# Per-head projections and causal self-attention in one block, row-score groups interleaved with the stack tiles, two stack tiles written out by VectorE

## The chip, the cores and the metric

The kernel runs on one core of one Trainium2 chip. The metric is the device time of one execution in microseconds. PE is TensorE (PEld its weight loads), DVE is VectorE, ACT is ScalarE, POOL is GpSimd, SP is the engine that issues the transfers used here.

## The reference, cut to what matters

The program is a small network of four parts, each a cross-attention and a feed-forward part, on 2 batches of 512 tokens of width 128. Five times it computes causal self-attention with 16 heads of width 8: once in the dense path of the first part ("layer L0" here), and once in each of the four decoder layers of the third part ("like layers" here, since they are alike). In a like layer queries and keys are also rotated:

```python
h = rmsnorm(x, n1[l])
qkv = h @ Wqkv[l].T + bqkv[l]
q, k, v = jnp.split(qkv, 3, axis=-1)
q = apply_rope(split_heads(q, H), cos, sin)
k = apply_rope(split_heads(k, H), cos, sin)
v = split_heads(v, H)
o = merge_heads(sdpa(q, k, v, causal_bias)) @ Wo[l].T + bo[l]
x = x + o
```

`sdpa` is the product of queries and keys, scaled, with the causal mask, then the softmax over keys and the product with v. The kernel subtracts each row's maximum before the exponential.

## The kernel before, in words

Each stage is a function that records instructions for several engines. The order of an engine's instructions is the order in which the code is written; between engines there are semaphores. Stages stand in blocks. A block ends with a meeting of all engines (the branches of L87 in the traces): no engine goes into the next block before all have come to the end of this one. `core.joined()` puts several stages into one block, and there an engine goes from one stage to the next without a meeting. Semaphores of a block are zeroed in the next one.

Three stages matter.

**`project_heads` (L859).** There are four jobs t = 0 to 3: queries and keys of batch 0, then of batch 1. For each job PE makes the product (L905, in a like layer also the one for the rotation, L907). In a like layer DVE rotates it (L987, L989). ACT rounds it to f16, `high` (L962), and DVE makes the rest in f16, `low` (L995). Then PE spreads the 16 heads over the partitions: 4 "stack tiles" for each job, 16 in all, n = 0 to 15, each of two 128x512 f16 matmuls (L923, L924) into PSUM bank n % 2. So tile n waits until tile n - 2 is written out. ACT writes them out (L949); in layer L0 DVE writes out tiles 1, 3, 5 and 7 (L947). After the first eight tiles PE makes v for all tokens (L914), which ACT writes out at the end (L977).

With the stack tiles of unit 0 (four heads of one batch are a unit, and there are 8) PE begins the row maxima of unit 0: 8 "row-score groups" g = 0 to 7, each 2 score matmuls of 128, 512, 384 or 256 columns (L839) and 8 small mask matmuls (L845) into two PSUM banks. DVE takes the maximum of each group (L855), of 256, 1024, 768 or 512 elements a partition. Group g waits for the maximum of group g - 2. Two groups follow each second tile from n = 9 on. `spin` (L338) is a dummy matmul of 128x512 f16 that nobody reads: one ahead of each stack tile from n = 8 on and two ahead of each group from g = 2 on, 20 in a call.

**`self_attention` (L1022)**, a block of its own. PE begins with 2 dummies, makes the first two groups of unit 1, adds the maxima to the queries of unit 0 (`join_maxima`, L1097 and L1099), 4 dummies, and goes on to the scores (L1119), with one dummy ahead of each in unit 0. ACT writes out the joined tile (L1206) and makes the exponentials (L1219). For unit u the later groups of unit u + 1 are laid between its scores.

**`attention_output` (L1264)** multiplies by the output weights. In a like layer it begins with the bias (L1272) and stands at the head of a block with cross-attention, feed-forward and the next layer's `project_heads`.

## Time and profile before

| what | us |
|---|---|
| median of 3 runs | 1503.79 (1503.32 to 1507.02) |
| the profiled execution | 1503.34 |
| its span | 1501.4 |
| mean granted clock of PE | 0.973 |
| busy PE, DVE, ACT, POOL | 1346.4, 906.2, 718.1, 156.4 |

The span reaches from the first to the last instruction; 1.9 us of the execution lie around it. A row of the timeline gives the start, the time until the end of the group, the engine, the line, the operation with its output and inputs, how often, and in brackets how long the engine had been idle and who ended that. When the same operation follows itself, the duration of the group is the time from the first start to the last end; ends of matmuls overlap the next starts.

### The profile page before, as it was taken

Reading aid. Unit: us, or ns where it says so; the run is one execution under the profiler, and the core shown is the slowest. Engines: PE = TensorE matmul, PEld = TensorE weight load, DVE = VectorE, ACT = ScalarE, POOL = GpSimd, SP = SyncE. Lnnn points to the kernel's source line nnn. Section 1 sums busy time; section 2 is a strip of 40 time slices with the busy share of each in tenths; the row PEclk is TensorE's granted clock in tenths of the full one; section 3 lists DMA queues with packets and bytes.
Section 4 is the critical chain, followed back from the end, with each engine's and each line's share of the span. In section 5 each row is a group of like instructions: output and inputs, shape, how many; then the busy total and the mean of one; then the engine's idle time right before and its main releaser. Section 6 shows DMA issues by size and latency. Waiting matters only on the chain. (4 is left out here: it accounts for less than half of the span.)

```text
span 1501.4 us, 27658 instructions
## 1 busy us (share of the span) xinstructions
PE 1346.4 (90%) x11015; PEld 815.9 (54%) x11015; DVE 906.2 (60%) x2240; ACT 718.1 (48%) x1572; POOL 156.4 (10%) x216
## 2 busy tenths in 40 slices
PE   5799898889999888998999799988598999997998
PEld 4444464556545454455544554545245677774776
DVE  4568465754568555866577655854643677775333
ACT  2458322222258554865468446844242566663111
POOL 1212100100003120222013201211000000000000
PEclk9999999999999999999999999999898999998999
DMA  3100000200000000000000000001101100000000
GB/s 114 76 10 3 0 1 1 85 20 1 1 22 3 1 20 11 14 2 8 13 24 2 1 20 22 3 1 45 46 12 41 75 2 1 1 2 1 1 0 15
DMA packets 5455, 27.02 MB, mean 18 GB/s; under 512 B 656, under 2 KB 3024, under 8 KB 4560
## 3 DMA queue, kind: packets, MB, share of 16 engines
q1 hardware_dynamic: 5328, 25.26, 4.6%
q8 instruction: 88, 1.44, 0.4%
q14 instruction: 39, 0.32, 0.1%
HBM read 24.73 MB, written 0.52 MB: 17 GB/s over the span
## 5 line engine op out<-in xcount | busy, mean ns | idle before, releaser
L855 DVE TENSOR_REDUCE minus_max<-ps 128x2 f16<-128x1024 f32 (+2 forms) x320 | 252.3, 826 | 90.2 <-PE ps L845 89.6
L1219 ACT ACTIVATE scratch<-ps 128x512 f32<-128x512 f32 (+1 forms) x480 | 231.5, 537 | 59.0 <-PE ps L1119 52.6
L1381 PEld LDWEIGHTS ps<-weights,hidden 128*128 128x128 f32 x1216 | 144.8, 193 | 28.9 <-issue 24.0
L1193 POOL TENSOR_SCALAR_AFFINE_SELECT scratch<-scratch 128x512 f32<-128x512 f32 x160 | 99.6, 634 | 581.5 <-ACT scratch L1219 581.5
L1381 PE MATMUL ps<-weights,hidden 128*128 128x128 f32 x1216 | 145.3, 276 | 3.9 <-DVE hidden L1448 3.9
L1119 PE MATMUL ps<-stacks 32*128 32x512 f16 (+3 forms) x640 | 141.7, 301 | 0.2
L338 PE MATMUL ps<-pick 128*128 128x512 f16 x390 | 116.9, 394 | 21.4 <-PEq L87 10.0
L1133 PE MATMUL ps<-scratch,stacks 128*32 128x256 f32 (+2 forms) x1600 | 123.7, 390 | 0.0
L1448 DVE TENSOR_TENSOR hidden<-hidden,ps 128x512 f32<-128x512 f32 x88 | 60.3, 687 | 98.0 <-ACT hidden L1421 97.6
L1421 ACT ACTIVATE hidden<-ps 128x512 f32<-128x512 f32 x88 | 52.5, 596 | 135.3 <-PE ps L1360 135.3
L1119 PEld LDWEIGHTS ps<-stacks 32*128 32x128 f16 x640 | 44.9, 92 | 100.1 <-ACT scratch L1219 48.3
L839 PE MATMUL ps<-stacks 32*128 32x128 f16 (+3 forms) x640 | 97.0, 305 | 0.8
L845 PEld LDWEIGHTS ps<-row_masks 32*128 32x128 bf16 x2560 | 88.4, 93 | 16.0
L1359 PE MATMUL ps<-x_t,weights 128*128 128x512 f32 x176 | 92.6, 608 | 4.9 <-DVE hidden L1448 4.0
L845 PE MATMUL ps<-row_masks 32*128 32x128 bf16 (+3 forms) x2560 | 95.3, 194 | 0.0
L1360 PE MATMUL ps<-x_t,weights 128*128 128x512 f32 x176 | 91.7, 603 | 0.0
L814 POOL TENSOR_TENSOR scratch<-scratch,row_rsum 128x512 f32<-128x512 f32 x48 | 50.3, 1047 | 287.4 <-DVE row_rsum L796 287.4
L949 ACT ACTIVATE stacks<-ps,consts 128x512 f16<-128x512 f32 x76 | 49.7, 687 | 47.9 <-PE ps L924 47.4
L338 PEld LDWEIGHTS ps<-pick 128*128 128x128 f16 x390 | 34.4, 100 | 67.7 <-issue 25.2
L1920 PE MATMUL ps<-x_t,scratch 128*128 128x512 f32 x128 | 68.8, 622 | 0.0
L1475 DVE SCALAR_TENSOR_TENSOR x<-ps,comb,x 128x128 f32<-128x128 f32 x128 | 36.0, 345 | 52.4 <-PE ps L1381 52.4
L1937 PE MATMUL ps<-scratch 128*128 128x128 f32 x512 | 67.5, 275 | 0.0
(297 smaller groups left out, 2303.3 us busy)
## 6 DMA issues: line engine op xcount, KB each, us to landing
weights<-in_l3f SPq DMA_DIRECT2D x1, 4184.0 KB, 12.3
weights<-in_l1f SPq DMA_DIRECT2D x1, 3076.0 KB, 10.2
weights<-in_l2b SPq DMA_DIRECT2D x4, 768.5 KB, 4.3
weights<-in_l2a SPq DMA_DIRECT2D x4, 707.5 KB, 4.1
weights<-in_l0f SPq DMA_DIRECT2D x1, 2756.0 KB, 9.3
weights<-in_l3x SPq DMA_DIRECT2D x1, 2126.0 KB, 8.9
weights<-in_l0x SPq DMA_DIRECT2D x1, 2114.0 KB, 10.7
weights<-in_l2f SPq DMA_DIRECT2D x1, 1616.5 KB, 6.6
```

Of the source, the lines that this page charges most:

```text
L338: core.nc.tensor.matmul(core.ps[:, SPIN_BANK, :] if bank is None else bank, left, right, start=True, stop=True)
L839: nc.tensor.matmul(banks[:, k, 0:(i + 1) * P], core.q_stack[head_rows(j), c, b * S + i * P:b * S + (i + 1) * P], core.k_stack[head_rows(j) ...
L845: last = nc.tensor.matmul(banks[:, k, i * P + HROWS * r:(i + 1) * P], core.row_masks[head_rows(j), 0, r, :], core.row_masks[head_rows(j), ...
L855: return core.nc.vector.tensor_reduce(core.minus_max[:, u % 2, i, first:first + HROWS + 1:HROWS], banks[:, :, 0:(i + 1) * P], AX.X, ALU.ma ...
L1119: last = nc.tensor.matmul(ring_bank(place_of_tile(n))[:, col:col + w], core.k_stack[head_rows(j), c, b * S + kt * P:b * S + (kt + 1) * P], ...
L1133: last = nc.tensor.matmul(ps[head_rows(j), 7, lo:hi], core.v_ones[:, b * NTB + kt, HPC * c + j, :], core.head_probs[:, (u % 2) * HPC + j, ...
L1193: nc.gpsimd.affine_select(diagonal, diagonal, pattern=[[0, HPC], [1, P]], compare_op=ALU.is_ge, fill=0.0, base=0, channel_multiplier=-1).t ...
L1219: nc.scalar.activation(core.head_probs[:, (u % 2) * HPC + k % HPC, at:at + w], ring_bank(place_of_tile(n))[:, 0:w], ACT.Exp, scale=float(H ...
L1359: nc.tensor.matmul(ps[:, 2 * (n % 2), :], gate[:, e * n_chunks + c, :], half, start=True, stop=True)
L1360: nc.tensor.matmul(ps[:, 2 * (n % 2) + 1, :], up[:, e * n_chunks + c, :], half, start=True, stop=True).then_inc(gate_ready, 1)
L1381: last = nc.tensor.matmul(ps[:, 4 + h % 2, i * P:(i + 1) * P], core.hidden[:, h % 2, c, i * P:(i + 1) * P], down[:, e * n_chunks + c, :], ...
L1920: nc.tensor.matmul(ps[:, t % 2, :], core.u3[:, (t // NTB) % 2, i * P:(i + 1) * P], x_t[:, b * S:(b + 1) * S], start=True, stop=True).then_ ...
```

## The change

- `self_attention` has no block of its own any more. In layer L0 it stands in the block of cross-attention and `project_heads`; the four like layers stand in one block with all that is between them. Nine block ends are gone. Semaphores can be used again in a block, since a stage counts on from where the last call of its name stopped (`Signal`).
- What the meetings gave is now waited for by name: PE waits for the written-out tiles of a unit before its first group (`unit_in`), for the first maxima and v before the first `join_maxima`, and before `attention_output` for the last results (`done`). SP issues the load of the next weights after the first 8 maxima.
- In `project_heads` the fourth job's product comes after tile 1. Group g comes right behind tile n = g + 6, one for each tile, where two came behind each second tile from n = 9. All 20 dummies go, and so do the 2 at the head of `self_attention`.
- DVE takes the maximum of group 0 ahead of `low` of the fourth job. In layer L0 it writes out tiles 1 and 3 behind `low` of the second job, and 5 and 7 behind that of the third. In the like layers DVE writes out tiles 11 and 14, behind the maxima of groups 4 and 7.
- ACT writes out v behind tiles 10 and 12.
- The first `join_maxima` comes between the two first groups of unit 1.

The rest of the diff replaces `wait_ge(signal, n)` by `wait_ge(*signal.at(n))` and the like, and gives each stage a name.

```diff
+class Signal:
...
+    def at(self, n):
+        assert not self.closed
+        return self.sem, self.base + n
...
+    def again(self):
+        self.closed = True
+        return Signal(self.sem, self.base + self.count)
...
+    first_group = NC + 2
+    SHARED = {1: (1, 3), 2: (5, 7)}
+    LENT = {2 * NC + 3: 4, 3 * NC + 2: 7}
...
-            return n % 2 == 1 and not turned and n < 2 * NC
+            return n in LENT if turned else n % 2 == 1 and n < 2 * NC
...
+            for t in range(3):
+                project(t)
...
-                    if t >= 2:
-                        spin(core, 1, stack_bank(n))
...
-                    if t >= 2 and c % 2 == 1:
-                        for g in ((t - 2) * NC + c - 1, (t - 2) * NC + c):
-                            if g == 0:
-                                emptied(pe, 0)
-                                emptied(pe, first_key_stack)
-                            elif g == 1:
-                                pe.wait_ge(low_ready, 4)
-                            else:
-                                pe.wait_ge(max_ready, g - 1)
-                            if g >= 2:
-                                for k in range(2):
-                                    spin(core, 1, row_banks(g)[:, k, :])
-                            row_scores(core, 0, g, row_banks(g)).then_inc(rows_ready, 1)
+                                     stop=True).then_inc(*stacked.up(1))
+                    if n == 1:
+                        project(3)
+                    g = n - first_group
+                    if 0 <= g < GROUPS:
+                        if g == 0:
+                            heads.unit_in(pe, 0)
+                        elif g == 1:
+                            pe.wait_ge(*low_ready.at(4))
+                        else:
+                            pe.wait_ge(*max_ready.at(g - 1))
+                        row_scores(core, 0, g, row_banks(g)).then_inc(*rows_ready.up(1))
...
-            act.wait_ge(v_ready, 1)
-            for b in range(B):
-                nc.scalar.activation(core.v_ones[:, b * NTB:(b + 1) * NTB, :, 0:HD],
-                                     ps[:, 4 + b, :].rearrange("p (n h d) -> p n h d", n=NTB, h=H), ACT.Copy).then_inc(v_out, 1)
+                if n in (3 * NC - 2, 3 * NC):
+                    b = (n - 3 * NC + 2) // 2
+                    act.wait_ge(*v_ready.at(1))
+                    nc.scalar.activation(core.v_ones[:, b * NTB:(b + 1) * NTB, :, 0:HD],
+                                         ps[:, 4 + b, :].rearrange("p (n h d) -> p n h d", n=NTB, h=H), ACT.Copy).then_inc(*v_out.up(1))
...
-            for t in range(3):
-                if turned:
+            for t in range(len(jobs)):
+                if turned and t + 1 < len(jobs):
                     rotate(t + 1)
+                if t == len(jobs) - 1:
+                    dve.wait_ge(*rows_ready.at(1))
+                    row_maxima(core, 0, 0, row_banks(0)).then_inc(*max_ready.up(1))
                 low(t)
-            for n in range(2 * NC):
-                if by_vector(n):
-                    evacuate(dve, n)
-            low(3)
-            for n in range(2 * NC, len(jobs) * NC):
-                g = n - 2 * NC
-                if by_vector(n):
-                    evacuate(dve, n)
-                dve.wait_ge(rows_ready, g + 1)
-                row_maxima(core, 0, g, row_banks(g)).then_inc(max_ready, 1)
-
-
-def self_attention(core, extra=None, fold=None):
+                for n in SHARED.get(t, ()):
+                    if by_vector(n):
+                        evacuate(dve, n)
+            for g in range(1, GROUPS):
+                dve.wait_ge(*rows_ready.at(g + 1))
+                row_maxima(core, 0, g, row_banks(g)).then_inc(*max_ready.up(1))
+                for n in LENT:
+                    if by_vector(n) and LENT[n] == g:
+                        evacuate(dve, n)
+    return heads
...
+class Heads:
+
+
+    def __init__(self, emptied, product, v_out, max_ready):
+        self.emptied, self.product, self.v_out, self.max_ready = emptied, product, v_out, max_ready
+
+    def unit_in(self, engine, u):
+
+        b, c = u // NC, u % NC
+        for i in range(2):
+            self.emptied(engine, (2 * b + i) * NC + c)
+
+    def values_in(self, engine):
+        engine.wait_ge(*self.v_out.at(B))
+
+    def first_maxima_in(self, engine, n=GROUPS):
+        engine.wait_ge(*self.max_ready.at(n))
+
...
+            heads.first_maxima_in(sp)
+            load.start(sp)
...
-            return ps[:, 2 * (n % 2):2 * (n % 2) + 2, :]
+            return ps[:, 2 * ((n + 1) % 2):2 * ((n + 1) % 2) + 2, :]
...
                 n = group(u, g)
+                if g == 0:
+                    heads.unit_in(pe, u)
+                if n == 0:
+                    heads.first_maxima_in(pe, GROUPS - 1)
+                if n == 1:
+                    heads.emptied(pe, 2 * B * NC - 2)
+                    heads.emptied(pe, 2 * B * NC - 1)
...
-
-            spin(core, 2, ring_bank(0))
+                last.then_inc(*raw_turned.up(1))
+
             maxima(1, 0)
+            heads.first_maxima_in(pe)
+            heads.values_in(pe)
+            join_maxima(0)
             maxima(1, 1)
-            join_maxima(0)
             spin(core, 4, ring_bank(1))
...
+        def done(engine):
+            engine.wait_ge(*attended_ready.at(UNITS))
+            engine.wait_ge(*exp_ready.at(TILES * UNITS))
+            if fold is not None:
+                engine.wait_ge(*evacuated.at(2))
+    return done
...
+            if before is not None:
+                before(pe)
...
-            project_heads(core, x_t, w["wq"], w["wk"], w["wv"], before=between, load=load_dense)
-        l1x = Fields(core.weights_1, "l1x")
-        self_attention(core, extra=loader(l1x, ins["l1x"]))
+            heads = project_heads(core, x_t, w["wq"], w["wk"], w["wv"], before=between, load=load_dense)
+            self_attention(core, heads, load_l1x)
         with core.joined():
...
-            self_attention(core, extra=loader(l2b, ins["l2b"][layer]),
-                           fold=ContextFold(core, core.ctx_t, w["wk_cross"], w["wv_cross"], w["wq_cross"], w["wo_cross"]))
-            last = layer == L2_LAYERS - 1
-            with core.joined():
-                load_next = Load(core, l2f, ins["l2f"]) if last else Load(core, l2a, ins["l2a"][layer + 1])
-                second = Norm(core, z, "rms", 1e-6, w["n2"], banks=(7, 3))
-                third = Norm(core, z, "rms", 1e-6, l2b["n3"], squares=range(NT - 1), scalars=(5, 7))
-                attention_output(core, w["wo_t"], z, w["bo"], w["bv"], after=second)
+            for layer in range(L2_LAYERS):
+                last = layer == L2_LAYERS - 1
+                load_b = Load("load_b", core, l2b, ins["l2b"][layer])
+                attended = self_attention(core, heads, load_b, ContextFold(core, core.ctx_t, w["wk_cross"], w["wv_cross"],
+                                                                          w["wq_cross"], w["wo_cross"]))
+                second = Norm("norm_a", core, z, "rms", 1e-6, w["n2"], banks=(7, 3))
+                third = Norm("norm_b", core, z, "rms", 1e-6, l2b["n3"], squares=range(NT - 1), scalars=(5, 7), load=load_b)
+                attention_output(core, w["wo_t"], z, w["bo"], w["bv"], before=attended, after=second)
                 cross_attention(core, x_t, z, "mask", before=second, after=third)
-                after = None if last else Norm(core, z, "rms", 1e-6, w["n1"], load=load_next)
+                load_a = Load("load_a", core, l2f, ins["l2f"]) if last else Load("load_a", core, l2a, ins["l2a"][layer + 1])
+                after = None if last else Norm("norm_a", core, z, "rms", 1e-6, w["n1"], load=load_a)
                 feed_forward(core, x_t, 1, 4, l2b.tiled("wg"), l2b.tiled("wu"), l2b.tiled("wd"), z, add=True,
-                             before=third, after=after, load=load_next)
```

PE in the second like layer where tiles and groups meet (L338 are dummies; L863 and L869 are L839 and L845 of before). Before, tiles 14 and 15 and the head of group 6:

```order
L338 MATMUL ps<-pick 128x512
L923 MATMUL ps<-scratch,pick 128x512
L924 MATMUL ps<-scratch,pick 128x512
L338 MATMUL ps<-pick 128x512
L923 MATMUL ps<-scratch,pick 128x512
L924 MATMUL ps<-scratch,pick 128x512
L338 MATMUL ps<-pick 128x512 x2
L839 MATMUL ps<-stacks 128x384 x2
L845 MATMUL ps<-row_masks 128x128 x2
```

In the change, tile 8 behind v with group 2, and tile 9:

```order
L953 MATMUL ps<-scratch,pick 128x512
L954 MATMUL ps<-scratch,pick 128x512
L863 MATMUL ps<-stacks 128x512 x2
L869 MATMUL ps<-row_masks 128x128 x2
L869 MATMUL ps<-row_masks 128x96 x2
L869 MATMUL ps<-row_masks 128x64 x2
L869 MATMUL ps<-row_masks 128x32 x2
L953 MATMUL ps<-scratch,pick 128x512
L954 MATMUL ps<-scratch,pick 128x512
```

Each tile brings one group, and no dummy stands between.

PE at the seam of projections and attention. Before, from the last mask matmul to the first scores:

```order
L845 MATMUL ps<-row_masks 128x32 x2
L87 UNCONDITIONAL_BRANCH
L1074 UNCONDITIONAL_BRANCH
L338 MATMUL ps<-pick 128x512 x2
L839 MATMUL ps<-stacks 128x128 x2
...
L1097 MATMUL ps<-stacks,ident_half 128x512
L1099 MATMUL ps<-ident_half,minus_max 128x128 x4
L338 MATMUL ps<-pick 128x512 x5
L1119 MATMUL ps<-stacks 128x512
```

In the change:

```order
L869 MATMUL ps<-row_masks 128x32 x2
L953 MATMUL ps<-scratch,pick 128x512
L954 MATMUL ps<-scratch,pick 128x512
L953 MATMUL ps<-scratch,pick 128x512
L954 MATMUL ps<-scratch,pick 128x512
L1126 UNCONDITIONAL_BRANCH
L863 MATMUL ps<-stacks 128x128 x2
...
L1156 MATMUL ps<-stacks,ident_half 128x512
L1158 MATMUL ps<-ident_half,minus_max 128x128 x4
L863 MATMUL ps<-stacks 128x128 x2
...
L362 MATMUL ps<-pick 128x512 x5
L1178 MATMUL ps<-stacks 128x512
```

The block's end (L87) and two dummies are gone, and the joined maxima stand ahead of the second group of unit 1. The branch at L1126 is the one into the stage's code, as L1074 was before.

DVE in the same layer, from the last job but one. Before:

```order
L987 SCALAR_TENSOR_TENSOR scratch<-ps,weights,tables 128x512 x2
L989 TENSOR_TENSOR scratch<-scratch 128x512
L995 TENSOR_TENSOR scratch<-scratch 128x512
L987 SCALAR_TENSOR_TENSOR scratch<-ps,weights,tables 128x512 x2
L989 TENSOR_TENSOR scratch<-scratch 128x512
L995 TENSOR_TENSOR scratch<-scratch 128x512 x2
L855 TENSOR_REDUCE minus_max<-ps 128x2 x8
L87 UNCONDITIONAL_BRANCH
L1225 UNCONDITIONAL_BRANCH
L855 TENSOR_REDUCE minus_max<-ps 128x2 x16
```

In the change (L1016 to L1024 are L987 to L995, L879 is L855, L975 is the writing out of a tile):

```order
L1016 SCALAR_TENSOR_TENSOR scratch<-ps,weights,tables 128x512 x2
L1018 TENSOR_TENSOR scratch<-scratch 128x512
L1024 TENSOR_TENSOR scratch<-scratch 128x512
L1016 SCALAR_TENSOR_TENSOR scratch<-ps,weights,tables 128x512 x2
L1018 TENSOR_TENSOR scratch<-scratch 128x512
L1024 TENSOR_TENSOR scratch<-scratch 128x512
L879 TENSOR_REDUCE minus_max<-ps 128x2
L1024 TENSOR_TENSOR scratch<-scratch 128x512
L879 TENSOR_REDUCE minus_max<-ps 128x2 x4
L975 TENSOR_SCALAR stacks<-ps,consts 128x512
L879 TENSOR_REDUCE minus_max<-ps 128x2 x3
L975 TENSOR_SCALAR stacks<-ps,consts 128x512
```

One maximum has moved ahead of the last `low`, and two tiles are written out among the maxima.

## Rows read from the trace of the kernel before

**Rows 1.** The page of the whole run, busy time of each engine.

```profile
PE 1346.4 (90%) x11015; PEld 815.9 (54%) x11015; DVE 906.2 (60%) x2240; ACT 718.1 (48%) x1572; POOL 156.4 (10%) x216
```

**Rows 2.** Timeline of PE, second like layer: start us, us, group, [idle before it].

```profile
574.76 1.12 PE L905 MATMUL ps<-x_t,weights 128*128 128x512 f32 x2 [0.84 <-ACT x_t L287]
...
578.29 0.38 PE L923 MATMUL ps<-scratch,pick 128*128 128x512 f16 x1
...
583.75 1.95 PE L914 MATMUL ps<-weights,x_t 128*128 128x128 f32 x16
585.53 0.38 PE L338 MATMUL ps<-pick 128*128 128x512 f16 x1
...
589.14 0.39 PE L839 MATMUL ps<-stacks 32*128 32x512 f16 x2
...
589.60 0.60 PE L338 MATMUL ps<-pick 128*128 128x512 f16 x2
...
598.09 0.59 PE L338 MATMUL ps<-pick 128*128 128x512 f16 x2 [1.14 <-PEq L87]
...
598.99 0.39 PE L1097 MATMUL ps<-stacks,ident_half 128*128 128x512 f16 x1
...
600.62 0.38 PE L1119 MATMUL ps<-stacks 32*128 32x512 f16 x1
```

**Rows 3.** Timeline of ACT, the same stretch.

```profile
578.93 2.65 ACT L949 ACTIVATE stacks<-ps,consts 128x512 f16<-128x512 f32 x4 [2.68 <-PE ps L924]
```

**Rows 4.** Timeline of DVE, the same stretch.

```profile
578.17 0.69 DVE L995 TENSOR_TENSOR scratch<-scratch 128x512 f16<-128x512 f32 x1
...
583.80 0.69 DVE L995 TENSOR_TENSOR scratch<-scratch 128x512 f16<-128x512 f32 x1 [0.98 <-ACT scratch L962]
587.34 0.76 DVE L855 TENSOR_REDUCE minus_max<-ps 128x2 f16<-128x256 f32 x2 [2.85 <-PE ps L845]
589.71 2.10 DVE L855 TENSOR_REDUCE minus_max<-ps 128x2 f16<-128x1024 f32 x2 [1.61 <-PE ps L845]
592.96 1.83 DVE L855 TENSOR_REDUCE minus_max<-ps 128x2 f16<-128x1024 f32 x2 [1.15 <-PE ps L845]
596.09 1.59 DVE L855 TENSOR_REDUCE minus_max<-ps 128x2 f16<-128x768 f32 x2 [1.31 <-PE ps L845]
```

**Rows 5.** Timeline of PE, layer L0, the same work.

```profile
68.01 3.68 PE L905 MATMUL ps<-x_t,weights 128*128 128x512 f32 x4 [0.69 <-ACT x_t L287]
71.50 0.40 PE L923 MATMUL ps<-scratch,pick 128*128 128x512 f16 x1
...
76.16 0.39 PE L923 MATMUL ps<-scratch,pick 128*128 128x512 f16 x1 [2.65 <-DVE stacks L947]
...
77.61 0.39 PE L923 MATMUL ps<-scratch,pick 128*128 128x512 f16 x1 [0.42 <-DVE stacks L947]
...
96.37 0.38 PE L1119 MATMUL ps<-stacks 32*128 32x512 f16 x1
```

**Rows 6.** Timeline of DVE, layer L0, its own evacuations.

```profile
76.80 0.75 DVE L947 TENSOR_SCALAR stacks<-ps,consts 128x512 f16<-128x512 f32 x1 [0.70 <-PE ps L924]
```

**Rows 7.** Timeline of DVE at the end of the second like layer's attention.

```profile
670.77 0.29 DVE L1235 TENSOR_TENSOR hidden<-ps,head_rsum 128x128 f32<-128x128 f32 x1
```

**Rows 8.** Timeline of PE at the same place.

```profile
671.45 0.46 PE L1272 MATMUL ps<-weights 128*128 128x128 f32 x2 [1.02 <-PEq L87]
```

**Rows 9.** Timeline of PE, first like layer, first stack tile and first scores.

```profile
417.85 0.38 PE L923 MATMUL ps<-scratch,pick 128*128 128x512 f16 x1
...
440.18 0.38 PE L1119 MATMUL ps<-stacks 32*128 32x512 f16 x1
```

**Rows 10.** Stretches: busy time of PE, PEld, DVE, ACT, POOL; then PEclk, DMA.

```profile
64.00:68.00 4.00, 2.27 (x7) 0.67 (x5) 1.83 (x11) 2.02 (x6) 0.00 (x0) 1.00 0.02 4
68.00:72.00 4.00, 3.99 (x7) 1.50 (x8) 1.29 (x2) 0.93 (x2) 0.00 (x0) 0.57 0.00 0
72.00:80.00 8.00, 4.17 (x20) 1.57 (x19) 3.15 (x5) 3.72 (x6) 0.00 (x0) 1.00 0.00 0
```

More of the change, by code:

```diff
@@ L42, in __init__ @@
         self.nc, self.ctx, self.ins, self.out = nc, ctx, ins, out
-        self.sets = [[ctx.enter_context(nc.semaphore(f"stage_{i}_signal_{j}")) for j in range(SIGNALS)]
-                     for i in range(2)]
+        self.sets = [[ctx.enter_context(nc.semaphore(f"stage_{i}_signal_{j}")) for j in range(n)]
+                     for i, n in enumerate(SIGNALS)]
         self.n_blocks = 0
@@ L99, in link @@
         count[0] += 1
-        instruction.then_inc(done, 1)
-        engine.wait_ge(done, count[0])
+        instruction.then_inc(*done.up(1))
+        engine.wait_ge(*done.at(count[0]))
     return link
@@ L646, in tensor @@
                                         core.k_spread[:, b, 64 * i:64 * i + 64], start=True, stop=True)
-        last.then_inc(self.product, 1)
+        last.then_inc(*self.product.up(1))
         for b in range(B):
@@ L882, in by_vector @@
         def by_vector(n):
-            return n % 2 == 1 and not turned and n < 2 * NC
+            return n in LENT if turned else n % 2 == 1 and n < 2 * NC
         def emptied(engine, n):
             if by_vector(n):
-                engine.wait_ge(out_by_vector, sum(by_vector(m) for m in range(n + 1)))
+                engine.wait_ge(*out_by_vector.at(sum(by_vector(m) for m in range(n + 1))))
             else:
-                engine.wait_ge(out_by_scalar, sum(not by_vector(m) for m in range(n + 1)))
+                engine.wait_ge(*out_by_scalar.at(sum(not by_vector(m) for m in range(n + 1))))
+        heads = Heads(emptied, product, v_out, max_ready)
         @block.tensor
@@ L956, in high @@
                 if turned:
[L957 removed]
+                    act.wait_ge(*whole_ready.at(t + 1))
                     source = core.rotated[:, i, half]
                 else:
[L960 removed]
+                    act.wait_ge(*product.at(t + 1))
                     source = ps[:, 2 * t, :]
[L962 removed]
+                nc.scalar.activation(core.high[:, i, half], source, ACT.Copy).then_inc(*high_ready.up(1))
             if before is not None:
@@ L1321, in feed_forward @@
 def feed_forward(core, x_t, n_experts, n_chunks, gate, up, down, acc, comb=None, b1=None, b2=None, add=False,
-                 before=None, after=None, load=None):
+                 before=None, after=None, load=None, weights=None):
     nc, ps = core.nc, core.ps
     halves = [(e, b) for e in range(n_experts) for b in range(B)]
-    with core.stage(10) as (block, (gate_ready, act_ready, hidden_ready, hidden_ready_b, output_ready, accumulated,
+    with core.stage("feed_forward", 10) as (block, (gate_ready, act_ready, hidden_ready, hidden_ready_b, output_ready, accumulated,
                                   comb_turned, comb_out, bias_ready, bias_in, *_)):
@@ L1340, in _ @@
         def _(pe):
+            if weights is not None:
+                weights.here(pe)
             if b2 is not None:
@@ L1807, in _ @@
                     if h % 4 == 3:
-                        last.then_inc(product, 1)
+                        last.then_inc(*product.up(1))
             for h in range(H3):
@@ L2441, in finish @@
 def finish(core):
-    with core.stage() as (block, (written, *_)):
+    with core.stage("finish", 1) as (block, (written, *_)):
         @block.sync
         def _(sp):
-            sp.dma_start(core.out.rearrange("(n p) d -> p n d", p=P), core.x).then_inc(written, 16)
-            sp.wait_ge(written, 16)
+            sp.dma_start(core.out.rearrange("(n p) d -> p n d", p=P), core.x).then_inc(*written.up(16))
+            sp.wait_ge(*written.at(16))
 def rows_of(v):
```

918 lines of the change are left out of this document (462 added, 456 removed).

## Prediction

> **What bounds the kernel now.** I read the page first: PE is busy for 1346.4 us of 1501.4, far ahead of the others [rows 1]. That doesn't say that PE's own work is the bound everywhere, since the dummies count as busy. So I went to the timelines of the stretch that the change rewrites, engine by engine, in the second like layer. PE begins the last two jobs' products at 574.76 and the first tile at 578.29. The first eight tiles are through when v starts at 583.75, the part with groups begins at 585.53, the attention at 598.09, the joined maxima at 598.99, and the first scores at 600.62 [rows 2]. In the first like layer it is the same: 417.85 to 440.18 is 22.33 us, as 578.29 to 600.62 is [rows 2, 9]. The reader is to see two limits. In the first eight tiles ACT is the slowest: it writes out 4 in 2.65 us, 0.66 each [rows 3], while two matmuls of a tile take 0.43 of PE (a second 512-column matmul adds 0.22 to a group: 0.60 for two against 0.38 for one [rows 2]). In the last eight PE is: DVE is idle 1.2 to 2.9 us ahead of each pair of maxima and always waits for PE's mask matmuls [rows 4]. Part of what PE does there is dummies.
>
> **A like layer, walked through.** I take durations from before and lay them in the new order.
>
> *Head.* The third job's products end at 576.5 (half of the 3.53 us from 574.76 to 578.29). `low` of the first two jobs is ready for it: the second's starts at 578.17 [rows 4], the first's one rotation earlier. Tiles 0 and 1 run 576.5 to 577.4, the last products to 579.1, and tiles 2 and 3 follow. ACT has tile 3 out at 581.0. Then it has `high` of the third job and tile 4, and of the fourth job ahead of tile 6, about as long as a tile each, and each PE tile waits for the one two before. So tile 7 starts at 583.1 against 583.3 before: the early start is eaten by ACT. I count nothing for it.
>
> *Middle.* Group 0 stands between tiles 6 and 7. DVE takes its maximum (0.76 us for two of 256 [rows 4], so 0.4), and only then `low` of the fourth job (0.69 [rows 4]), ready at 584.2. Group 1 needs it. So group 1 runs at 584.3 and v starts at 584.7, 0.9 later than now (583.75). This is a wait that the change adds; behind it on PE stand v and all tiles from 8 on. v lasts 1.78 (583.75 to 585.53), so tile 8 starts at 586.4.
>
> *Tiles 8 to 15 with groups 2 to 7.* On PE a group of 512 columns takes 0.46 (589.14 to 589.60 [rows 2]), the shorter ones down to 0.36, together 2.5, and 8 tiles 3.5: 5.9. DVE has six maxima in pairs of 2.10, 1.83 and 1.59 [rows 4], 5.5 less some 0.2 of overlapping ends, and tile 11 among them. A written-out tile of DVE takes 0.75 in layer L0 [rows 6], some 0.67 where more work follows: 5.9 too. The first maximum can start at 587.45, so the last ends at 593.4. Now this takes until 597.7 (596.09 and 1.59 [rows 4]).
>
> *Seam.* The joined maxima start at 593.6 instead of 598.99, group 1 of unit 1 at 594.2 (it waits for tile 14 from DVE and 15 from ACT, both out at 594.1), then four dummies and one, and the first scores at 595.7. That is 4.9 before 600.62. The same walk with the old order gives 600.46 where the trace has 600.62, so it is 0.16 early; I take **4.7 us a layer**. As a check by terms: 20 dummies at 0.22 are 4.3, two more 0.4, the meeting 0.4 (DVE ends at 597.68, PE starts at 598.09), together 5.1, less the 0.9 of the later v, plus the tail that now overlaps. The four dummies ahead of the first scores stay and cover ACT's 0.6 for the joined tile. DVE is through with both groups of unit 1 before the first scores, as before, so I see nothing given back in unit 0.
>
> Does DVE's help pay? Without it ACT would have 8 tiles and v in these 8 us, at 0.66 each no more than 6.4; the walk gives the same within 0.2. I count nothing.
>
> **Layer L0.** PE starts the products of the third job at 68.01 and the first tile at 71.50, at half clock [rows 5, 10]; later it waits 2.65 us for a tile of DVE [rows 5], which stands in the code behind a third `low` that waits for ACT. In the new order tiles 0 and 1 run at 69.8 to 71.5, the last product to 72.4. From there DVE sets the pace: four tiles at 0.75 [rows 6], two `low` and group 0. Tile 7 is made at 76.0 and written out at 77.4, group 1 starts at 78.4 and v at 78.8. From v's start to the first scores a like layer needs 11.1 (584.65 to 595.7), here 0.2 less without the lent tiles: 89.7 against 96.37 [rows 5]. **6.7 us.**
>
> **The other seam.** DVE ends its last work at 671.06 (670.77 and 0.29 [rows 7]) and PE starts the bias at 671.45 [rows 8]. By a semaphore PE follows DVE in 0.06 (DVE's tile ends at 77.55 [rows 6], PE's next starts at 77.61 [rows 5]). 0.34 saved, in 4 like layers **1.4 us**; layer L0 keeps this meeting.
>
> **What could cost.** PE gets two more waits a unit for units 1 to 7, 70 in all. No row prices a wait that is already met. Below is 0, since PE's queue can take it in while the array works (in the stretch read, waits stand ahead of nearly every tile, and they don't show), above is the 0.06 of a semaphore, 4.2 in all. I take 0, the nearer. The next weights are issued some 4 us earlier than now and used only in the feed-forward part.
>
> **Sum.** 4 x 4.7 + 6.7 + 1.4 = 26.9. The profiled execution had 1503.34, a span of 1501.4 and 1.9 around it; 1503.34 - 26.9 = 1476.4. The median is 0.45 higher, so 1476.9.
>
> **Rivals.**
>
> *The clock falls (0.18).* The dummies go, and PE sits idle more. Between 64 and 68 PE was busy for 2.27 of 4 us, and between 68 and 72 the granted clock was 0.57; but between 72 and 80 it was busy for 4.17 of 8 and the clock stayed at 1.00 [rows 10]. So the rows speak on both sides. The likeliest place is layer L0, where PE has three short pieces of work between 74.9 and 78.4. A fall costs (1 - 0.57) x 4 = 1.7 us of PE's time. In L0 alone: 1478.6. In each of the five stages: 26.9 - 8.6 = 18.3, 1485.5. The Trainium skill, "TensorE: Matmul & The Clock Gate", in the section on HAM oscillation, warns that PE should not be left idle for long, since the clock is halved for it. By that rule all five stages are in danger, as the dummies were the guard; the stretch from 72 to 80 doesn't agree with it so strictly, which is why it gets no more.
>
> *DVE or ACT eats more of it (0.10).* In the new order DVE's and PE's work are both 5.9 in the last eight tiles, and each group waits for the maximum two before. Each such hand-over may cost more than 0.06. If half of the gain of a stage goes, 2.4 in each like layer and 3.4 in L0, plus 1.4: 14.4, 1489.4. For it: little slack on both. Against it: the same walk hit the old order to 0.16.
>
> *More than the sum (0.07).* The first unit of attention starts on a DVE that has no backlog, and some of the 0.5 us hand-overs of tiles in the head go. 1 us more a layer: 1472.
>
> *Slower (0.03).* With no dummies the clock stays at its lower level through the whole stretch. From v to the scores PE has about 1.8 + 5.9 + 2.3 = 10 us of work, which would double. A like layer then nets a loss of 5.3, layer L0 one of 3.3, and the four seams give 1.4: 21.2 + 3.3 - 1.4 = 23.1 more, 1526.9. The gain is gone from 26.9 / 5 = 5.4 us of loss a stage, three falls in a row; the shares of PE's busy time in the new stretch, over 0.6 in most of it, speak against it.
>
> *No change (0.02).* If the scores waited for something that isn't moved, as the maxima of unit 1, the early start would be taken back. DVE was idle ahead of them, so I see no such thing.
>
> The rest, 0.60, is my sum, with 3 us to either side.
>
> **The numbers.** Predicted 1476.9. The range goes from 1471, which takes in most of the case of more, to 1486, which takes in the extra waits (1481.1) and one fall in each stage; left out are the half-eaten gain, the slow and the unchanged case and a little beyond the lower end, 0.19 in all. Faster by over 0.3% (4.5 us, which is what can be told from no change here) holds in all but the last two: 0.95, same 0.02, slower 0.03.
>
> **What would show it.** First scores in the like layers 20.9 us after the third job's products start (574.76 to 595.7), now 25.9; in L0 21.7, now 28.4. v 0.9 us later relative to the products than now. DVE's idle time ahead of its maxima in the middle under 0.3 each. The granted clock at 1.00 through the stages, and at 78 to 82 in L0 the one place where I'd look for a fall. The bias 0.1 behind DVE's last work. Wrong would be: PE waiting for DVE's maxima or for `low` of the fourth job by over 1 us more than said, a unit of attention that takes longer than now, or a granted clock of 0.5 in these stretches.

## The result, and the profile after

The median is 1477.81 us (1476.93 to 1478.94, 4 runs), that of before 1503.55 in 4 runs; the ratio is 0.9826, interval 0.9808 to 0.9843. Forecast were 1476.9 and 1471 to 1486. The profiled execution took 1476.93 with a span of 1475.2 at a mean granted clock of 0.973, as before.

The page of after, busy time of each engine, to be read against [rows 1]:

```profile
PE 1325.7 (90%) x10905; PEld 809.0 (55%) x10905; DVE 910.4 (62%) x2248; ACT 713.4 (48%) x1564; POOL 156.9 (11%) x216
```

110 dummies fewer, and PE is busy for 20.7 us less. Timeline of PE, second like layer, for [rows 2] (L934 and L936 are the products, L953 and L954 the tiles, L946 is v, L863 the score matmuls of a group, L1156 the joined maxima, L362 dummies, L1178 the scores):

```profile
566.19 1.13 PE L934 MATMUL ps<-x_t,weights 128*128 128x512 f32 x2 [0.84 <-ACT x_t L311]
...
572.05 0.38 PE L953 MATMUL ps<-scratch,pick 128*128 128x512 f16 x1 [0.44 <-ACT stacks L977]
...
575.67 0.23 PE L863 MATMUL ps<-stacks 32*128 32x128 f16 x2 [0.58 <-DVE scratch L1024]
...
575.97 2.05 PE L946 MATMUL ps<-weights,x_t 128*128 128x128 f32 x16
577.86 0.38 PE L953 MATMUL ps<-scratch,pick 128*128 128x512 f16 x1
...
582.90 0.39 PE L953 MATMUL ps<-scratch,pick 128*128 128x512 f16 x1 [0.17 <-DVE stacks L975]
...
585.13 0.39 PE L1156 MATMUL ps<-stacks,ident_half 128*128 128x512 f16 x1
...
586.07 1.25 PE L362 MATMUL ps<-pick 128*128 128x512 f16 x5
587.26 0.38 PE L1178 MATMUL ps<-stacks 32*128 32x512 f16 x1
```

I count from the third job's products, here 566.19, in [rows 2] 574.76. v starts at 9.78 (before 8.99), the joined maxima at 18.94 (24.23), the first scores at 21.07 (25.86). **4.79 us** are gained. The other like layers agree to 0.01. PE waits once for `low` of the fourth job (L1024), and between tile 8 and the joined maxima only 0.17. DVE in the same stretch, for [rows 4]:

```profile
574.59 0.43 DVE L879 TENSOR_REDUCE minus_max<-ps 128x2 f16<-128x256 f32 x1 [0.86 <-PE ps L869]
574.93 0.68 DVE L1024 TENSOR_TENSOR scratch<-scratch 128x512 f16<-128x512 f32 x1
...
578.96 3.23 DVE L879 TENSOR_REDUCE minus_max<-ps 128x2 f16<-128x1024 f32 x3 [2.45 <-PE ps L869]
582.10 0.74 DVE L975 TENSOR_SCALAR stacks<-ps,consts 128x512 f16<-128x512 f32 x1
582.76 2.15 DVE L879 TENSOR_REDUCE minus_max<-ps 128x2 f16<-128x512 f32 x3
584.82 0.74 DVE L975 TENSOR_SCALAR stacks<-ps,consts 128x512 f16<-128x512 f32 x1
```

From 578.96 to the joined maxima it doesn't wait: of the idle 1.2 to 2.9 us ahead of each pair of [rows 4] only one is left, the 2.45 ahead of group 2, in which PE makes v. PE in layer L0, for [rows 5]:

```profile
66.74 1.55 PE L934 MATMUL ps<-x_t,weights 128*128 128x512 f32 x2 [0.69 <-ACT x_t L311]
...
77.17 0.23 PE L863 MATMUL ps<-stacks 32*128 32x128 f16 x2 [1.77 <-DVE scratch L1024]
...
77.47 3.68 PE L946 MATMUL ps<-weights,x_t 128*128 128x128 f32 x16
...
90.25 0.38 PE L1178 MATMUL ps<-stacks 32*128 32x512 f16 x1
```

and the granted clock there, for [rows 10]:

```profile
72.00:76.00 4.00, 2.61 (x19) 0.75 (x18) 2.75 (x4) 2.78 (x5) 0.00 (x0) 1.00 0.00 0
76.00:77.50 1.50, 0.33 (x11) 0.29 (x11) 1.11 (x3) 0.00 (x0) 0.00 (x0) 1.00 0.00 0
77.50:81.00 3.50, 3.50 (x21) 3.46 (x18) 0.43 (x1) 0.00 (x0) 0.00 (x0) 0.51 0.00 0
```

The first scores come at 23.51, before at 28.36: 4.85 gained. v takes 3.68 instead of the 1.95 of [rows 2], since the clock is at its lower level (0.51, 1.2 GHz) from 77.5 to 81. It was also low over the products, 67.3 to 70.7, as it was in the kernel before from 68.1 to 71.5, so the two lengths can be compared. At the end of attention DVE and then PE, for [rows 7, 8]:

```profile
657.41 0.29 DVE L1295 TENSOR_TENSOR hidden<-ps,head_rsum 128x128 f32<-128x128 f32 x1
```

```profile
657.75 0.49 PE L1341 MATMUL ps<-weights 128*128 128x128 f32 x2 [0.68 <-DVE hidden L1295]
```

PE is 0.05 behind DVE, where it was 0.39: 0.34 saved at the bias. Of this 0.30 reaches the product with the output weights: in the first like layer after is 9.08 ahead of before at the first scores and 9.38 ahead there.

### The profile page after: what moved, and what is told of

It reads as the page before. It is cut to its first block and busy times, and to the rows that moved or that the text cites. A ratio compares the mean times of both kernels' runs of the same rounds, so it can differ in the third digit from the quotient of the medians.

```text
span 1475.2 us, 27360 instructions
## 1 busy us (share of the span) xinstructions
PE 1325.7 (90%) x10905; PEld 809.0 (55%) x10905; DVE 910.4 (62%) x2248; ACT 713.4 (48%) x1564; POOL 156.9 (11%) x216
## 3 DMA queue, kind: packets, MB, share of 16 engines
q8 instruction: 87, 1.43, 0.4%
## 5 line engine op out<-in xcount | busy, mean ns | idle before, releaser
L879 DVE TENSOR_REDUCE minus_max<-ps 128x2 f16<-128x1024 f32 (+2 forms) x320 | 252.6, 826 | 70.8 <-PE ps L869 70.5
L1178 PE MATMUL ps<-stacks 32*128 32x512 f16 (+3 forms) x640 | 141.8, 301 | 0.2
L863 PE MATMUL ps<-stacks 32*128 32x128 f16 (+3 forms) x640 | 98.5, 304 | 5.0 <-DVE scratch L1024 4.1
L1178 PEld LDWEIGHTS ps<-stacks 32*128 32x128 f16 x640 | 44.9, 92 | 101.0 <-ACT scratch L1279 48.4
L869 PEld LDWEIGHTS ps<-row_masks 32*128 32x128 bf16 x2560 | 90.2, 93 | 16.0
L869 PE MATMUL ps<-row_masks 32*128 32x128 bf16 (+3 forms) x2560 | 97.7, 194 | 0.0
L362 PE MATMUL ps<-pick 128*128 128x512 f16 x280 | 78.4, 388 | 15.9 <-PEq L111 4.3
L742 PE MATMUL ps<-hidden,scratch 128*128 128x128 f32 x384 | 53.4, 282 | 13.8 <-ACT scratch L779 13.8
L2148 DVE TENSOR_REDUCE scratch<-ps 128x1 f32<-128x512 f32 x64 | 44.3, 692 | 33.4 <-PE ps L1991 33.4
## 6 DMA issues: line engine op xcount, KB each, us to landing
weights<-in_l1f SPq DMA_DIRECT2D x1, 3076.0 KB, 10.2
```

Of the source, the lines that this page charges most:

```text
L362: core.nc.tensor.matmul(core.ps[:, SPIN_BANK, :] if bank is None else bank, left, right, start=True, stop=True)
L863: nc.tensor.matmul(banks[:, k, 0:(i + 1) * P], core.q_stack[head_rows(j), c, b * S + i * P:b * S + (i + 1) * P], core.k_stack[head_rows(j) ...
L869: last = nc.tensor.matmul(banks[:, k, i * P + HROWS * r:(i + 1) * P], core.row_masks[head_rows(j), 0, r, :], core.row_masks[head_rows(j), ...
L879: return core.nc.vector.tensor_reduce(core.minus_max[:, u % 2, i, first:first + HROWS + 1:HROWS], banks[:, :, 0:(i + 1) * P], AX.X, ALU.ma ...
L1178: last = nc.tensor.matmul(ring_bank(place_of_tile(n))[:, col:col + w], core.k_stack[head_rows(j), c, b * S + kt * P:b * S + (kt + 1) * P], ...
```

## The experiments

Lengths are counted from the third job's products to the first scores, in the like layers / in L0. Before has 25.86 / 28.36, the change 21.07 / 23.51. Medians of before beside these runs were 1507.22 (the two with dummies, meetings back, ACT alone), 1506.13 (v early, warm L0, one dummy, the three together) and 1506.11 (old order, lean); single runs of before went from 1501.22 to 1511.21. The change itself wasn't run beside them: its 1477.81 stands beside a before of 1503.55, about 0.2% lower. A stage of the traces repeats to 0.01 where the clock doesn't fall in it, so I read the stages first. Where the clock fell in a stage, I say so.

**Dummies out.** In the kernel before, the 20 dummies of `project_heads` are gone and nothing else.

```diff
-                    if t >= 2:
-                        spin(core, 1, stack_bank(n))
...
-                            if g >= 2:
-                                for k in range(2):
-                                    spin(core, 1, row_banks(g)[:, k, :])
```

> The kernel before with one edit: the 20 dummy matmuls of project_heads are gone (order, blocks and everything else as before). Theory 1, the walk of the prediction: in the last eight tiles PE is the limit and the dummies are its work on the path. Walking the old order without them gives the first scores 3.2 us earlier in each of the five stages, 16.3 in all: 1503.5 - 16.3 = 1487.2. Theory 2, the order is what gains: dummies only fill time in which PE would wait for DVE's maxima anyway; then at most 1 us a stage, 1498 or more. Theory 3, the clock: without dummies it falls to half in each stage, which takes 1.7 us a stage back: 1495.8.

Measured: 1487.45, ratio 0.9868 (0.9841 to 0.9895); 22.33 / 25.18. So 3.53 of the 4.79 come from this edit alone. PE, second like layer, at the seam:

```profile
584.41 0.30 PE L845 MATMUL ps<-row_masks 32*128 32x128 bf16 x8
586.37 0.59 PE L338 MATMUL ps<-pick 128*128 128x512 f16 x2 [1.66 <-PEq L87]
```

Now the last two maxima lie bare behind PE's last mask matmuls: 1.66 of idle time, 1.14 in [rows 2]. In the first like layer the clock fell at the meeting (0.50 from 428 to 432), and that stage took 24.42. This fall is absent in before, where the dummies stand; from the products to the bias the layer took 2.7 more than the other three. In L0 the clock fell a second time, from 76.2 to 79.6, over the tiles ahead of v.

**Dummies back.** The change with its 20 dummies ahead of tiles and groups again.

```diff
+                    if t >= 2:
+                        spin(core, 1, stack_bank(n))
...
+                        if g >= 2:
+                            for k in range(2):
+                                spin(core, 1, row_banks(g)[:, k, :])
```

> The changed kernel with the 20 dummies of project_heads put back at the same places (one ahead of each tile from 8 on, two ahead of each group from 2 on), in the new order and in one block. Theory 1: the walk gives the first scores 3.4 us later in a like layer and 3.6 in layer L0, 17.4 in all, less 1.7 if the clock then doesn't fall in L0: 1477.8 + 15.7 = 1493.5. Theory 2, the order gains: the interleaved order keeps most of its gain and the dummies lie in waits: at most 1 us a stage, under 1483.

Measured: 1503.19, ratio 0.9969 (0.9946 to 0.9992); 25.07 / 27.61. The dummies cost 4.00 in the new order, and nine block ends, the interleaving and DVE's help together give 0.79 while they stand. My 1493.5 was wrong: 4 x 4.00 + 4.10 = 20.1 above 1477.8 is 1497.9. The rest lies outside these stages. Part of it is falls of the clock: in this trace it is low for 6.8 us after the attention of each of the four like layers, in the change's for 6.8 and 3.4 us after the first two.

**Meetings back.** The change with a block of its own for attention: two meetings a layer, no waits by name.

```diff
+        with core.joined():
+            self_attention(core, Met(), Load("load_b", core, l1x, ins["l1x"]))
...
+            with core.joined():
+                self_attention(core, Met(), Load("load_b", core, l2b, ins["l2b"][layer]),
...
+            with core.joined():
                 second = Norm("norm_a", core, z, "rms", 1e-6, w["n2"], banks=(7, 3))
```

> The changed kernel with self_attention in a block of its own again, so that the nine meetings of all engines are back; the waits by name that the meetings make needless are gone, order and dummies as in the change. Theory 1: the walk gives the first scores 1.2 us later in each of five stages, and 0.34 at four other seams: 7.2 in all, 1485.0. Theory 2, a meeting costs only its 0.4: 9 x 0.4 = 3.6, 1481.4. Theory 3, it costs all the idle time that the trace puts on it, 5 x 1.14 + 4 x 1.02 = 9.8: 1487.6.

Measured: 1484.70, ratio 0.985 (0.9825 to 0.9874); 22.14 / 24.40. PE and ACT, second like layer:

```profile
587.00 0.38 PE L954 MATMUL ps<-scratch,pick 128*128 128x512 f16 x1
587.41 0.69 ACT L977 ACTIVATE stacks<-ps,consts 128x512 f16<-128x512 f32 x1 [0.70 <-PE ps L954]
588.46 0.23 PE L863 MATMUL ps<-stacks 32*128 32x128 f16 x2 [1.09 <-PEq L111]
```

The meeting costs 1.07 in a like layer. Most of it isn't its own length: PE ends at 587.38, ACT is through with its last tile at 588.10, 0.72 later, and PE goes on 0.36 behind that. In the change the group of unit 1 runs while ACT writes out that tile. L0 isn't to be compared: the clock stayed up over its products and was low from 76.8 to 83.7.

**Old order in the one block.** The change with products, groups and `low` in the order of before, all like tiles on ACT, no dummies in `project_heads`. In L0 DVE writes out its four tiles at the places of the change.

```diff
-            for t in range(3):
+            for t in range(4):
                 project(t)
...
-                    g = n - first_group
-                    if 0 <= g < GROUPS:
+                    pair = (n - 2 * NC - 1, n - 2 * NC) if t >= 2 and c % 2 == 1 else ()
+                    for g in pair:
...
-                if t == len(jobs) - 1:
-                    dve.wait_ge(*rows_ready.at(1))
-                    row_maxima(core, 0, 0, row_banks(0)).then_inc(*max_ready.up(1))
```

> The changed kernel with the old order put back in the one block, still without dummies: all four products ahead of the tiles, groups in pairs behind each second tile from 9 on, the last low ahead of all maxima, all like tiles written out by ACT. Theory 1 (the gain is the dummies and the meeting, and the interleaved order is worth little): v 9.0 us after the third job's products and the first scores 21.3 to 21.5 in a like layer (20.92 with the new order and the same tiles on ACT), in L0 24.2 if the clock stays up; time 1480 to 1482. Theory 2 (the interleaving is what took the waits between groups away): 23.5 in a like layer, time 1488.

Measured: 1479.43, ratio 0.9824 (0.9788 to 0.986); 21.50 / 21.24. PE in the second like layer:

```profile
581.26 0.28 PE L863 MATMUL ps<-stacks 32*128 32x256 f16 x2 [0.32 <-DVE minus_max L879]
...
584.22 0.23 PE L863 MATMUL ps<-stacks 32*128 32x128 f16 x2 [0.81 <-DVE minus_max L879]
```

With groups in pairs PE waits 0.32 and 0.81 for maxima. The new order takes these waits away and adds the one for `low`: net 0.58 (21.50 to the 20.92 of the next run). The fourth like layer took 22.54, since the clock fell at its first scores (0.51 from 898.7 to 902.2).

In L0 the clock was low over the products (69.3 to 72.7), as in the change, but not in v. Its 21.24 is 2.27 shorter than the change's 23.51, and the fall in v is only 1.6 of that: in L0 the old order is the better one, by 0.6. v starts 8.74 behind the products here, 10.73 in the change, where PE waits 1.77 for `low`, and 11.50 in before. Up to v this run differs from before in the place of DVE's tiles alone, so most of these 2.8 is that place; up to 0.5 can be where the clock's fall over the products lies (first tile at 3.04 here, at 3.49 in before). My 24.2 had missed this.

**ACT alone.** The change without tiles lent to DVE.

```diff
-    LENT = {2 * NC + 3: 4, 3 * NC + 2: 7}
+    LENT = {}
```

> The changed kernel with LENT empty: ACT writes out all 16 stack tiles in the like layers, DVE none. Theory 1: DVE's maxima and PE are what limits the last eight tiles, ACT has room: 0.2 us less a like layer, 1477.0, not to be told from 1477.8. Theory 2, ACT is short there and DVE's help is worth the two tiles, 1.3 us a like layer: 1483.

Measured: 1480.19, ratio 0.9815 (0.9786 to 0.9843); 20.92 / 23.46. The help costs 0.15 a layer. It takes some 1.3 us of work off DVE's chain, and the stage gains a tenth of that, so DVE alone isn't the limit there. The stages did as forecast; the time came out 3.2 above my 1477.0.

**v early.** v behind tile 7 and ahead of group 1, so that it runs while DVE makes the last `low`.

```diff
-                if t == 2:
...
                         elif g == 1:
+                            pe.wait_ge(*low_ready.at(3))
+                            for m in range(NT):
+                                last = nc.tensor.matmul(ps[:, 4 + m // NTB, (m % NTB) * P:(m % NTB + 1) * P],
...
                             pe.wait_ge(*low_ready.at(4))
```

> The changed kernel with the 8 matmuls of v ahead of group 1 (behind tile 7, waiting for low of the third job) instead of behind it. Theory 1: PE waits there for low of the fourth job, 0.6 us in a like layer and 1.8 in layer L0, and v fits into that wait. The walk gives the first scores 0.8 us earlier in a like layer and 1.8 in L0, and since PE isn't idle there the clock doesn't fall, 1.7 more: 3.1 + 1.8 + 1.7 = 6.6, 1471.2. Theory 2: DVE's maxima are the limit from there on, and v's place only moves the wait: 1477.8 less at most the 1.7 of the clock. Theory 3: the clock's fall in L0 has nothing to do with that wait: 1472.9, with v at 3.6 us.

Measured: 1474.50, ratio 0.9789 (0.9756 to 0.9822); 20.33 / 20.01. v starts at 8.74. So the wait for `low` of the fourth job was on the path: 0.74 in a like layer. In L0 3.50 are gained. 1.6 of it is the fall in v, which didn't come (v takes 1.95), and 1.9 is v's own time, which now fits into the wait of 1.77. The stages give 4 x 0.74 + 3.50 = 6.5; the median is 3.3 below the change's, beside medians of before that lie 2.6 apart.

**Warm L0.** Six dummies in L0 ahead of that wait.

```diff
                         elif g == 1:
+                            if not turned:
+                                pe.wait_ge(*low_ready.at(3))
+                                spin(core, 6, ps[:, 4, :])
                             pe.wait_ge(*low_ready.at(4))
```

> The changed kernel with six dummy matmuls in layer L0 alone, in the 1.8 us in which PE waits for low of the fourth job ahead of group 1; v stays behind it. Theory 1: the fall of the granted clock at 77.5 follows from PE's idle time in 74 to 77, so with the dummies v takes 1.95 us and not 3.68, and the stage is 1.7 us shorter: 1476.1, seen in the trace. Theory 2: the fall comes anyway, as one came in other places with PE busy: v stays at 3.7, 1477.8.

Measured: 1475.68, ratio 0.9798 (0.9763 to 0.9834); 21.07 / 21.89. PE in L0:

```profile
75.16 1.46 PE L362 MATMUL ps<-pick 128*128 128x512 f16 x6
77.10 0.23 PE L863 MATMUL ps<-stacks 32*128 32x128 f16 x2 [0.48 <-DVE scratch L1027]
...
77.40 2.05 PE L946 MATMUL ps<-weights,x_t 128*128 128x128 f32 x16
```

v takes 2.05, as in the like layers, and the stage is 1.62 shorter. That is the price of the fall. The stage lies as in the change in all else: the products start at 66.66 (66.74), with the clock low from 67.4 to 70.8 (67.3 to 70.7). So here it was the six dummies that kept the clock up.

**One dummy at the seam** instead of four.

```diff
-            spin(core, 4, ring_bank(1))
+            spin(core, 1, ring_bank(1))
```

> The changed kernel with one dummy instead of four between the second group of unit 1 and the first scores. Theory 1: the joined tile is out 1.3 us behind its matmuls, and four dummies take longer than that: the first scores come 0.6 us earlier in each of five stages, 2.8 in all, 1475.0. Theory 2: unit 0 of attention runs at ACT's and DVE's pace, and what the scores gain at the seam is waited for within the unit: 1477.8.

Measured: 1477.66, ratio 0.9823 (0.979 to 0.9857); 20.57 / 19.95. The 0.50 is kept: unit 0, from joined maxima to joined maxima, is 8.17 instead of 8.67. In L0 the clock didn't fall this time, with no edit there, neither over the products nor in v. So of the 3.56 that L0 is shorter 0.50 is the dummies, 1.43 the products at full clock (group 1 comes 9.00 behind them instead of 10.43), and 1.63 v. Stretches in L0, first two of this kernel, then one of this kernel and one of the change that cover the same work up to v:

```profile
73.00:77.00 4.00, 2.14 (x18) 0.62 (x16) 2.93 (x6) 1.87 (x4) 0.00 (x0) 1.00 0.00 0
77.00:81.00 4.00, 3.74 (x42) 2.69 (x44) 1.08 (x3) 0.69 (x1) 0.00 (x0) 1.00 0.00 0
```

```profile
71.60:77.60 6.00, 3.44 (x32) 1.15 (x30) 3.87 (x6) 3.03 (x5) 0.00 (x0) 1.00 0.00 0
71.50:77.50 6.00, 3.44 (x32) 1.14 (x30) 3.87 (x6) 3.04 (x5) 0.00 (x0) 1.00 0.00 0
```

In the 6 us ahead of v PE is busy for 3.44 in both kernels, at nearly the same time of the run. In the change the clock then fell, here it didn't. The stage began at 68.26 instead of 66.74.

**The three together:** v early, one dummy at the seam, nothing lent.

```diff
+    LENT = {}
...
+                            pe.wait_ge(*low_ready.at(3))
+                            for m in range(NT):
...
+            spin(core, 1, ring_bank(1))
```

> The changed kernel with v ahead of group 1, one dummy at the seam, and ACT writing out all tiles in the like layers. Theory 1, the terms add: the walk gives 1.6 us in a like layer, 2.4 in L0 and 1.7 for the clock there: 10.4, 1467.4. Theory 2: DVE's maxima bound the stretch from group 2 on, so that only v's and the clock's part of L0 is left: 1474.

Measured: 1466.86, ratio 0.9754 (0.9723 to 0.9785); 19.68 / 19.49. This beats both kernels, and all three terms are kept: 21.07 less 0.74, 0.50 and 0.15 is 19.68.

**Lean.** The three together, and the 12 dummies in unit 0 gone.

```diff
-                if u == 0:
-                    spin(core, 1, ring_bank(place_of_tile(n)))
```

> The combination of v early, one dummy at the seam and all like tiles on ACT, and also without the 12 dummies ahead of unit 0's scores. Theory 1 (PE's dummies set the pace of unit 0, and ACT is next, idle for some 0.9 us of the 8.17): first unit from joined maxima to joined maxima 7.3 instead of 8.17, first scores unchanged at 19.68, time 1466.9 - 5 x 0.9 = 1462.4. Theory 2 (the maxima of unit 1 on DVE set it, or the next unit gives it back): first unit 8.0 or the second longer by as much, time 1466 to 1467. A fall of the clock in unit 0 would show as a granted clock near 0.5 there.

Measured: 1480.06 (1478.72 to 1499.78), ratio 0.9867 (0.979 to 0.9944), 13 slower than with them; 19.36 / 19.18. Unit 0 takes 7.59, near what theory 1 said, and the next unit 9.6 to 12.9 where it took 8.63. PE in the first like layer, from one joined maxima to the next:

```profile
429.65 0.39 PE L1155 MATMUL ps<-stacks,ident_half 128*128 128x512 f16 x1
...
432.82 0.39 PE L863 MATMUL ps<-stacks 32*128 32x512 f16 x2 [0.41 <-DVE minus_max L879]
...
437.24 0.61 PE L1155 MATMUL ps<-stacks,ident_half 128*128 128x512 f16 x1
```

Stretches of the second like layer, first of lean, then of the three together:

```profile
583.00:587.50 4.50, 4.07 (x64) 2.03 (x63) 2.85 (x5) 3.86 (x7) 0.00 (x0) 1.00 0.52 175
587.50:598.00 10.50, 9.79 (x114) 4.39 (x112) 6.57 (x9) 5.87 (x13) 2.50 (x4) 0.52 0.01 2
```

```profile
578.20:586.00 7.80, 7.80 (x112) 4.03 (x111) 5.98 (x8) 6.12 (x12) 1.86 (x3) 1.00 0.19 76
586.00:596.00 10.00, 9.86 (x177) 4.82 (x178) 7.67 (x12) 7.63 (x17) 3.12 (x5) 1.00 0.01 2
```

Without the dummies PE pauses 0.4 to 0.5 us for maxima in unit 0, and the clock goes to 0.52 over the 10.5 us shown, in L0 and the fourth like layer to 0.50 for 20.5 us, and falls in all five attentions (6.8 us in the first like layer, 10.2 in the third). The mean clock is 0.954 instead of 0.976. The Trainium skill, "TensorE: Matmul & The Clock Gate", section "A second HAM failure mode: psum-queue depth-cycling", describes a case like this one: short idles between groups of matmuls, often enough, make the clock go back and forth. These two runs agree with it.

## Why the prediction was right

**The like layers, 4.7.** Measured 4.79. The runs make a ladder of it: without dummies 25.86 to 22.33 (3.53), one block 22.33 to 21.50 (0.83, two dummies of the seam in it), the new order 21.50 to 20.92 (0.58), the lent tiles 20.92 to 21.07 (-0.15). The check by terms had 4.3 for the 20 dummies and 0.8 for meeting and two dummies. The first was too high in the old order: without them PE waits 0.33 for a maximum and 0.52 more at the meeting, 0.8 in all. In the new one it was 4.00. That the chain moved as a whole, and not by the sum of what was taken out, is why the walk was nearer than its terms.

**Its parts.** v came 0.79 later, forecast 0.9, for the named reason. The head gave nearly nothing (0.25: tile 7 starts at 8.29, before at 8.54), and PE does wait 0.44 and 0.49 for ACT there. The middle, from tile 8 to the joined maxima, took 577.86 to 585.13 = 7.27, forecast 586.4 to 593.6 = 7.2. DVE's help is worth nothing, as counted, and slightly less than that.

One term inside the middle was too low, and it was luck that it didn't show. The walk gave PE 3.5 for the eight tiles and 2.5 for the groups. From 577.86 to the group of unit 1 at 584.83 PE took 6.97, only 0.2 of it waiting: the groups are 2.5, the tiles 4.3, since a tile with a group behind it takes 0.54 and not 0.43:

```profile
577.86 0.38 PE L953 MATMUL ps<-scratch,pick 128*128 128x512 f16 x1
578.07 0.38 PE L954 MATMUL ps<-scratch,pick 128*128 128x512 f16 x1
578.39 0.39 PE L863 MATMUL ps<-stacks 32*128 32x512 f16 x2
```

In the walk DVE's chain was the later one. Its maxima were forecast to end 18.6 behind the products (593.4) and ended at 18.7. So PE and DVE nearly tie there (PE comes to the joined maxima 0.2 behind DVE's last one), where the walk had PE about 1 us ahead.

**Layer L0, 6.7.** Measured 4.85. This is the term that was off. It is the first rival at the place that I named: the clock fell in v. v then costs 3.68 instead of the 2.05 that it takes behind group 1 at full clock, 1.63 (forecast 1.7 a fall), and the run with six dummies got 1.62 of it back. With that 6.5 would be left. The remaining 0.2 is the stretch from v to the first scores, which at full clock is 11.14 here (19.95 - 9.31 + 0.50 in the run with one dummy) and was forecast as 10.9. Up to v the walk was right: group 1 was forecast 10.4 behind the products and came at 10.43. The value of the rival in L0 alone was 1478.6. What the prediction didn't see is that the new order has no part in this gain: the old order in one block is 0.6 better in L0, and in it v comes 2.8 earlier than in before, mostly by the new place of DVE's tiles.

**The other seam, 0.34.** Measured 0.30 to 0.34.

**The extra waits, 0.** From joined maxima to joined maxima a unit takes 7.88 before and after once the pipeline runs. Two more waits in it cost nothing that can be read.

**The sum.** 4 x 4.79 + 4.85 + 4 x 0.30 = 25.2; the two profiled executions differ by 26.4, the medians by 25.7. The rest is in places that the change doesn't touch. A fall at 37 to 41 us of before is absent after (1.3 up to the products of L0), and so is one in the third like layer (839.5 to 843; that part is 2.1 shorter beyond its seam). A fall at 152.6 to 156 in the tail of L0's attention is new (1.8), and one in the first like layer is 6.8 us long instead of 3.4 (0.8). So 1476.9 is nearer to the median than its terms deserve, and that is luck: L0's loss was partly made up by 0.4 in the like layers and by falls elsewhere, which I had not forecast and could not have.

**The other rivals** fell: DVE and ACT eat nothing of it (DVE runs without a gap from 578.96), and the clock stayed at 1.00 through the like stages although the guard was gone. The same holds for all 28 like stages of the seven traces that have the new order and no dummies in `project_heads` (lean left out). In the old order without them it doesn't: the clock fell in 2 of 8 (dummies out, first like layer; old order in one block, fourth), for 2.7 and 1.6 us. That the smaller waits of the new order are the reason isn't shown.

## What to carry to other kernels

Dummies that keep the clock up cost nearly their full length where the engine is the bound (3.5 and 4.0 us for 4.3 us of them here), so try each group of them apart, and look at every stage of the trace, not at one. The 20 of `project_heads`: in the new order no like stage fell without them, in the old order 2 of 8 did, and the run was still 1.3% shorter without them. 12 others, in the first unit of attention, cost 0.6 a stage, and without them the whole run was 13 longer. To price a new order of three engines, lay the durations of the trace end to end and check the walk on the old order first; sums of the parts taken out miss the waits that replace them. An order that is better in one stage can be worse in a like one, as in L0. Read a change of a few us in its stage, since falls of the clock in untouched places move the whole by 1 or 2 us each.

## What the hardware showed that I had not expected

How busy PE is just ahead doesn't alone decide whether the clock falls. L0's v fell in the change with PE busy for 3.44 of the 6 us before it, 0.33 of the last 1.5. It didn't in the run with one dummy at the seam, with the same 3.44 of 6. What differs in the traces is earlier: in the change the clock was low over the products (67.3 to 70.7), in the other run it wasn't. Whether that is the cause these runs don't show. Over the whole run the falls even out: the mean granted clock is 0.973 before and after, with the falls at other places.

A meeting of all engines costs more than its own length where the work around it overlaps: 0.36 behind the last engine by the trace, 1.07 in a like layer of the new order. In the old order, going into one block gave 0.83, but with two dummies out and the joined maxima ahead of the second group of unit 1, so the two numbers can't be set side by side.
